# A four-layer graph network on one core: 34 node neighbourhoods gathered in the preparation, casts of h on ScalarE in layer 1's last stage, the third layer's lists made in the second dense pass

## The diff under test

It does four things.

- **Neighbourhoods.** `NEAR_EARLY` = 34 of the node neighbourhoods, those of blocks 64 to 97, are gathered by POOL in the preparation, straight into `near`: three ahead of each of the last four waits for `l0_h`, 22 after the last window. POOL's and ACT's loops are split, so that iterations 64 to 100 issue no `near_got`.
- **Layer 1's last stage.** The two casts of a chunk go to ACT. DVE's work on a chunk is cut into pieces that are interleaved over chunks, so that ACT's cast has other DVE work beside it. The maxima of chunks 0 and 1 no longer wait for x.
- **Lists.** SP loads `edges_T` at the start of the second dense pass, behind the pass's first four loads and a wait for the z pieces, into `big` and no longer into the ring. DVE makes the lists after `update_pair` 0, 1 and 2.
- **Clearing.** DVE clears only the first half of the accumulators, in the pass; POOL clears the rest when the pass is over, ahead of its wait for `r_ready`; layer 4's sums are cleared in 14 parts in the third layer's second cycle. ACT copies the first indices before the last store to `r_table` has landed.

```diff
+NEAR_EARLY = 34
+NEAR_LOOPED = BLOCKS - NEAR_EARLY
+NEAR_A_WAIT = 3
...
-        edges = RING["adj"][:, 0, :, :].rearrange("p h j -> p (h j)").bitcast(I32).rearrange("p (k t) -> p k t", k=2)
+        edges = big[:, 0:2 * EVEN_COLS].bitcast(I32).rearrange("p (k t) -> p k t", k=2)
...
                 for k in range(4):
                     half(0, k, layer != "l1b")
+                if layer == "l1b":
+                    sp.wait_ge(S("piece"), 4 * 2 * CHUNKS)
+                    sp.dma_start(edges, A["edges_T"].rearrange("k p t -> p k t")).then_inc(S("ends_spread"), 16)
...
-                sp.wait_ge(S("adj_used"), DENSE["l1b"] * 2 * BLOCKS + (2 * BLOCKS - 2))
-                sp.dma_start(edges, A["edges_T"].rearrange("k p t -> p k t")).then_inc(S("adj_half0"), 16)
-                sp.wait_ge(S("r_ready"), 2)
+                sp.wait_ge(S("r_ready"), 3)
...
+            def near_early(first, last):
+                for b in range(max(first, NEAR_LOOPED), min(last, BLOCKS)):
+                    nc.gpsimd.indirect_dma_start(out=GRP["near"][:, b, :], out_offset=None, in_=dst_grains,
+                                                 in_offset=bass.IndirectOffsetOnAxis(GRP["near_i"][:, b:b + 1], 0)).then_inc(S("near_got"), 16)
...
                 if free > normed:
+                    if free > CHUNKS - 4:
+                        near_early(near_next, near_next + NEAR_A_WAIT)
+                        near_next += NEAR_A_WAIT
                     pool.wait_ge(S("l0_h"), free)
...
+            near_early(near_next, BLOCKS)
...
-                pool.wait_ge(S("r_ready"), 2)
+                pool.wait_ge(S("adj_used"), 2 * 2 * BLOCKS)
+                nc.gpsimd.memset(big[:, ACC_WORDS:(BLOCKS + 1) * HID], 0.0).then_inc(S("l2_cleared"), 1)
+                pool.wait_ge(S("r_ready"), 3)
...
+                g = slice(c * CH, (c + 1) * CH)
+                act.wait_ge(S("tail_normed"), earlier("tail_normed") + c + 1)
+                nc.scalar.copy(split(D + 1, BLOCKS)[:, g, 0, 0:D], h_sb[:, g, :]).then_inc(S("tail_top"), 1)
+                act.wait_ge(S("tail_rest"), earlier("tail_rest") + c + 1)
+                nc.scalar.copy(split(D + 1, BLOCKS)[:, g, 1, 0:D], TAIL["spare"]).then_inc(S("tail_mid"), 1)
...
+                act.wait_ge(S("r_ready"), 1)
+                for s in range(SLOTS):
+                    indices("l2", 0, s)
                 act.wait_ge(S("r_stored"), 16 * HALF_B)
                 act.sem_inc(S("r_ready"), 1)
-
-                act.wait_ge(S("r_ready"), 2)
-                for s in range(SLOTS):
-                    indices("l2", 0, s)
...
-            for c in range(CHUNKS):
-                add_maxima(c, c % 2, c // 2)
-                centre1(c)
-                if c >= 1:
-                    sources1(c - 1)
-            sources1(CHUNKS - 1)
+            for c in range(2):
+                maxima1(c)
+            dve.wait_ge(S("x_loaded"), 64)
+            centre1(0)
+            for c in range(1, CHUNKS + 1):
+                if c >= 2:
+                    last1(c - 2)
+                sources1(c - 1)
+                if 2 <= c < CHUNKS:
+                    maxima1(c)
+                rest1(c - 1)
+                if c < CHUNKS:
+                    centre1(c)
+            last1(CHUNKS - 1)
...
                 update_pair(0)
-                with dve.Fori(1, HALF_B) as i:
-                    update_pair(i)
-                dve.wait_ge(S("adj_half0"), 16 * (2 * HALF_B + 1))
-                src, dst = edges[:, 0, :], edges[:, 1, :]
+                dve.wait_ge(S("ends_spread"), 48)
                 link(vec.tensor_copy(src_st[:, 0:EVEN_COLS], src))
+                link(vec.tensor_scalar(src, dst, PART.bit_length() - 1, None, ALU.logical_shift_right))
                 dve.sem_inc(S("r_ready"), 1)
...
+                update_pair(1)
+                link(vec.scalar_tensor_tensor(rel_st[:, 0:EVEN_COLS], src, -float(PART), dst, ALU.mult, ALU.add))
...
-                clear("l2", HID)
-                dve.wait_ge(S("r_ready"), 2)
-                vec.memset(L2N["sums"][:, :, :], 0.0).then_inc(S("l3_sum"), 1)
+                update_pair(2)
+                link(vec.memset(big[:, 0:ACC_WORDS], 0.0))
+                with dve.Fori(3, HALF_B) as i:
+                    update_pair(i)
+                dve.sem_inc(S("r_ready"), 1)
+                dve.wait_ge(S("r_ready"), 3)
```

More of the change, by code:

```diff
@@ L658, in _ @@
                                              in_offset=bass.IndirectOffsetOnAxis(MP["cur"][:, c:c + 1], 0)).then_inc(S("map_got"), 16)
+            dst_grains = A["dst"].rearrange("(t e) -> t e", e=GRAINS)
             def gathers0():
[L660 to L671 removed]
+                for first, last, near in ((0, NEAR_LOOPED, True), (NEAR_LOOPED, ADJ_BLOCKS, False)):
+                    with pool.Fori(first, last) as b:
+                        for s in range(DEPTH):
+                            pool.wait_ge(S("l0_idx"), b * DEPTH + (s + 1))
+                            pool.sem_inc(S("pool_begun"), 1)
+                            if s == 0 and near:
+                                nc.gpsimd.indirect_dma_start(out=GRP["near_got"][:, :], out_offset=None, in_=dst_grains,
+                                                             in_offset=bass.IndirectOffsetOnAxis(GRP["near_cur"][:, 0:1], 0)
+                                                             ).then_inc(S("near_got"), 16)
+                            for k in range(SLOT):
+                                nc.gpsimd.indirect_dma_start(
+                                    out=rows0[:, s, k, :], out_offset=None, in_=q_table,
+                                    in_offset=bass.IndirectOffsetOnAxis(idx[:, s, k:k + 1], 0)).then_inc(S(f"l0_rows{s}"), 16)
@@ L778, in _, with indices0 @@
                 nc.scalar.copy(rel_st[:, cols], ps[:, 2 * (t % 2) + 1, 0:width]).then_inc(S("map_done"), 1)
-            def indices0(b, s):
-                if s == 0:
+            def indices0(b, s, near=True):
+                if s == 0 and near:
                     if not isinstance(b, int) or b:
-                        act.wait_ge(S("near_got"), b * 16)
+                        act.wait_ge(S("near_got"), b * 16 + NEAR_EARLY * 16)
                         nc.scalar.copy(GRP["near"][:, bass.ds(b - 1, 1), :].rearrange("p o e -> p (o e)"), GRP["near_got"][:, :])
-                    nc.scalar.copy(GRP["near_cur"][:, :], GRP["near_i"][:, bass.ds(b, 1)])
+                    if not isinstance(b, int) or b < NEAR_LOOPED:
+                        nc.scalar.copy(GRP["near_cur"][:, :], GRP["near_i"][:, bass.ds(b, 1)])
                 nc.scalar.copy(idx[:, s, :], src_st[:, bass.ds(b * (DEPTH * SLOT) + s * SLOT, SLOT)]).then_inc(S("l0_idx"), 1)
@@ L831, in _ @@
                     slot0(b, s)
-            with act.Fori(2, ADJ_BLOCKS) as b:
+            with act.Fori(2, NEAR_LOOPED - 1) as b:
                 act.wait_ge(S("adj_stored"), b * 64 - 64)
@@ L835, in _ @@
                     slot0(b, s)
+            act.wait_ge(S("adj_stored"), (NEAR_LOOPED - 2) * 64)
+            for s in range(2 * SLOTS):
+                slot0(NEAR_LOOPED - 1, s)
+            with act.Fori(NEAR_LOOPED, ADJ_BLOCKS) as b:
+                act.wait_ge(S("adj_stored"), b * 64 - 64)
+                for s in range(2 * SLOTS):
+                    slot0(b, s, False)
             for m in range(ITERS * SLOTS - 2, ITERS * SLOTS):
@@ L1616, in _ @@
                     join2(s, s, 0)
+                dve.wait_ge(S("l2_cleared"), 1)
                 gather_even(0, 0, 0)
@@ L1628, in slot @@
                         gather_even(c * CYCLE + (j - 3), (s - 3) % SLOTS, i + (s - 3) // SLOTS)
+                    if isinstance(c, int) and c == 1 and j < CHUNKS:
+                        ins = vec.memset(L2N["sums"][:, j * CH:(j + 1) * CH, :], 0.0)
+                        if j == CHUNKS - 1:
+                            ins.then_inc(S("l3_sum"), 1)
                 def reduced(w, k):
```

71 lines of the change are left out of this document (31 added, 40 removed).

## What the kernel has to compute

```python
h = jnp.maximum(_layernorm(x), 0.0)
x = x + segment_max(relu(concat([h[dst], h[src] - h[dst]]) @ W1 + b1) @ W2 + b2, dst)   # layer 1
h = jnp.maximum(_layernorm(x), 0.0)
x = x + sage(relu(sage(h)))              # layer 2: sage(h) = segment_mean(h[src], dst) @ W_l + b + h @ W_r
h = jnp.maximum(_layernorm(x), 0.0)
a = scatter_mean(relu(concat([h[src], edge_attr_32]) @ W1 + b1) @ W2 + b2, dst)
x = x + relu(concat([h, a]) @ W3 + b3) @ W4 + b4                                        # layer 3
h = jnp.maximum(_layernorm(x), 0.0)
x = x + segment_sum(h[src], dst)                                                        # layer 4
```

## Where the time went without the edit

| | |
|---|---|
| median of 3 runs | 10420.49 us (10420.1 to 10421.95) |
| the profiled execution: its own time, its span | 10423.67 us, 10421.8 us |
| busy: PE, PEld, DVE, ACT, POOL | 82%, 69%, 61%, 26%, 61% |
| preparation | 0 to 243 us |
| layer 1's loop, until DVE's last scan | 243 to 4430 us |
| layer 1's last stage, until PE has the last pieces | 4430 to 4605 us |
| first dense pass, z pieces, second dense pass | 4605 to 6350 us |
| changeover, until POOL's first wait is over | 6350 to 6390 us |
| layers 3 and 4 | 6390 to 10422 us |

### Its profile

One profiled execution on the slowest core, in us unless ns is written; L12 is line 12 of the kernel. 1 busy time (PEld: TensorE's weight loads), 2 busy tenths in 40 slices (PEclk: granted clock), 3 DMA queues, 4 the chain that ended last, 5 costly groups with the idle time before them and its releaser, 6 DMA issues.

```text
span 10421.8 us, 226283 instructions
## 1 busy us (share of the span) xinstructions
PE 8543.5 (82%) x64328; PEld 7226.6 (69%) x64329; DVE 6400.3 (61%) x13558; ACT 2716.1 (26%) x6375; POOL 6321.9 (61%) x6642
## 2 busy tenths in 40 slices
PE   4877777777777777739999998888888888888888
PEld 3655555555555555539999997777777777777777
DVE  7888888888888888851112224455555555555556
ACT  1444444444444444400001001111111111111110
POOL 3777777777777777730000004777777777777773
PEclk6777777878787877769999997578778778877778
DMA  3555555555555555459999994245555555555557
GB/s 85 161 169 164 170 168 164 169 170 164 166 172 163 164 174 164 157 182 355 356 355 354 378 378 175 66 124 148 148 145 146 147 147 146 147 146 147 146 145 233
DMA packets 916768, 1942.30 MB, mean 186 GB/s; under 512 B 204850, under 2 KB 604736, under 8 KB 865858
## 3 DMA queue, kind: packets, MB, share of 16 engines
q1 hardware_dynamic: 676304, 1603.67, 44.2%
q0 software_dynamic: 213488, 325.21, 13.3%
q10 hardware_dynamic: 26626, 9.63, 0.3%
HBM read 1493.06 MB, written 444.79 MB: 186 GB/s over the span
## 4 chain that ended last, share of the span: by engine, by line
POOL 46%; issue 23%; PE 20%; DVE 5%; DMA 4%; POOLq 1%; ACT 1%; DVEq 0%; ACTq 0%; SPq 0%
POOL rows L669 27%; POOL rows L717 19%; PE ps L2026 16%; DMA rows<-r_table,idx 3%; PE ps L2125 1%; POOL near_got L665 1%; DVE act L1508 1%; PE ps L1899 1%; PE ps L1848 0%; DVE big L1104 0%; POOL big L709 0%; PE ps L1941 0%; DVE oh_hot L1282 0%; DVE oh L1161 0%; PE ps L1998 0%
## 5 line engine op out<-in xcount | busy, mean ns | idle before, releaser
L717 POOL DMA_INDIRECT rows<-r_table,idx x3128 | 2971.4, 950 | 2747.2 <-ACT idx L743 1829.8
L669 POOL DMA_INDIRECT rows<-q_table,idx x3232 | 3061.1, 947 | 985.0 <-issue 983.5
L2026 PE MATMUL ps<-big,ring 128*128 128x195 bf16 (+1 forms) x19208 | 1701.5, 248 | 162.9 <-DVE big L1417 156.1
L2026 PEld LDWEIGHTS ps<-big,ring 128*128 128x128 bf16 x19208 | 1659.0, 98 | 181.7 <-DVE big L1417 100.4
L803 ACT CAST xh<-ps 128x784 f32 (+1 forms) x1616 | 1338.5, 828 | 1380.2 <-PE ps L1941 1344.5
L2103 PE MATMUL ps<-act,oh 128*128 128x128 f32 x6256 | 1205.1, 352 | 579.6 <-DVE big L1605 548.9
L2103 PEld LDWEIGHTS ps<-act,oh 128*128 128x128 f32 x6256 | 1017.8, 247 | 726.0 <-DVE big L1605 645.3
L1508 DVE TENSOR_TENSOR act<-ps,rows 128x512 f32<-128x512 f32 x782 | 540.5, 691 | 1506.0 <-DMA rows<-r_table,idx 1324.3
L1282 DVE TENSOR_TENSOR oh_hot<-ps,codes 128x1568 bf16<-128x1568 f32 x809 | 1426.3, 1763 | 0.0
L874 ACT ACTIVATE act<-act 128x512 f32<-128x512 f32 x782 | 492.3, 630 | 3321.7 <-DVE act L1508 3316.8
L1899 PE MATMUL ps<-big,ohT 128*128 x9708 | 1289.8, 215 | 4.9 <-DVE ohT L1258 4.8
(11 more groups left out here) (307 smaller groups left out, 7585.1 us busy)
## 6 DMA issues: line engine op xcount, KB each, us to landing
ring<-adjacency SPq DMA_DIRECT2D x196, 1792.0 KB, 8.4
big<-adjacency SPq DMA_DIRECT2D x626, 448.0 KB, 7.8
ring<-adjacency SPq DMA_DIRECT2D x196, 1344.0 KB, 8.3
adjacency<-xh SPq DMA_DIRECT2D x202, 896.0 KB
adjacency<-xh SPq DMA_DIRECT2D x202, 672.0 KB
rel_row<-step_rel SPq DMA_DIRECT2D x405, 256.0 KB
scan_table<-big SPq DMA_DIRECT2D x404, 256.0 KB
rows<-q_table,idx POOLq DMA_INDIRECT x3232
```

Of the source, the lines that this page charges most:

```text
L669: nc.gpsimd.indirect_dma_start(out=rows0[:, s, k, :], out_offset=None, in_=q_table, in_offset=bass.IndirectOffsetOnAxis(idx[:, s, k:k + 1] ...
L717: nc.gpsimd.indirect_dma_start(out=rows[:, s, k, :], out_offset=None, in_=r_table, in_offset=bass.IndirectOffsetOnAxis(idx[:, s, k:k + 1], ...
L2026: ins = mm(ps[:, k // 2, 0:3 * width], RING["adj"][:, k // 2, source, :], t[:, source, :, :].rearrange("p k f -> p (k f)"), start=source = ...
```

## On the chip

Faster: a run takes 0.63% less time than it did.

The changed kernel takes 10356.81 us (median of 4 runs, 10353.56 to 10358.23), the kernel before 10421.22 on the same chip: a ratio of 0.9937, 95% interval 0.9922 to 0.9953, 64.4 us less. The profiled execution took 10353.56 us, its span is 10351.7, 70.1 less than the span of before.

| stage, and its end | before | after | difference | predicted |
|---|---|---|---|---|
| preparation and loop, POOL's last gather of rows | 4414.31 | 4375.34 | -38.97 | -38.9 |
| until POOL's first gather of maxima | 20.35 | 21.31 | +0.96 | 0 |
| last stage, PE's first long stretch | 170.22 | 138.79 | -31.43 | -22 |
| first dense pass, DVE's last z piece | 903.31 | 902.35 | -0.96 | 0 |
| second dense pass, DVE's last reduction | 841.83 | 850.18 | +8.35 | +8 |

The account below looks back on a forecast made before the run. POOL's gathers in the two gather loops were taken as the bound. Terms -38.9 - 22 - 11.5 + 8 = -64.4 us against 10423.67 gave 10359, and 10356 for the median, 3.2 lower; range 10338 to 10387.

Parts of the forecast that it names:

- the rival of 5%: Layer 1's loop: PE's products pace it, so the 46.2 us are lost and the late start stays; 10402 us, 5%.
- The late start: Layer 1's loop: 22 gathers behind the last window end 8.3 us late at 1.42 each, costing +7.3 us.
- 46.2: Layer 1's loop: 37 gathers fewer, 1.25 us each, shorten it by 46.2 us before the late start's cost.
- two casts less are 1.31, times 14: Layer 1's last stage: two casts off DVE at some 0.66 us each, over 14 chunks, give -18.4 us.
- at most -24.8: Layer 1's last stage: floor from POOL's last gather at 4567.0, its landing of 2.8 and 10.3 of DVE work: 4580.1.
- the 5.2 of the maxima ahead of x: Layer 1's last stage: maxima of chunks 0 and 1, four operations each, lie ahead of x's arrival: -5.2 us.
- The rival on the clock: Second dense pass: just-in-time loads stop PE repeatedly, granting 1.2 GHz; 17 us more per slow pair, ten give 10526; 2%.
- the rival of 20%: Changeover: POOL's clearing holds up DVE's update from 6351.8 until 6355.3; +3.5 us, total 10360; 20%.
- Hidden: Changeover: POOL's clearing of 6237 words, taken as 5.3 us, costs nothing because 8.7 us hide it.
- the rival of 7%: Layer 1's last stage: every cast handoff stands bare, 28 x 0.73 = 20.4 us eats the casts' gain; 10377, 7%.
- The upper bound: Whole kernel: the terms' slow ends add up to -33.9 us, giving 10387 us.
- +5.6 for a clearing of 14.6 us: Range, changeover part: the slow-end sum's entry if POOL's clearing takes 14.6 us; the changeover term itself says -5.6.

Follow-up runs that it names:

- c_clear_dve: Changed kernel with POOL's clearing of 6237 words given to DVE, behind the last pair of blocks: 10356.73 us, ratio to before 0.9935.
- c_stt: Changed kernel, POOL still clearing, with the pair update's TENSOR_SCALAR left out and the mean's division put into the subtraction: 10355.30 us, ratio 0.9935.
- d_strips: Changed kernel with the edge list loaded in 7 strips, one behind every 6 pairs, lists after pairs 44 to 46: 10350.02 us, ratio 0.9928.
- d_lump_mid: Changed kernel with the edge list loaded in one piece behind pair 23 of the second pass, lists after pairs 26 to 28: 10356.38 us, ratio 0.9936.
- b_casts_dve: Changed kernel with the new interleaved order in layer 1's last stage, but both casts of a chunk on DVE: 10376.37 us, ratio 0.9954.
- b_no_interleave: Changed kernel with both casts on ACT, but DVE's old order within a chunk of layer 1's last stage: 10378.95 us, ratio 0.9956.
- after_again: The changed kernel unaltered, run again on another chip, where the kernel before takes 10437.88 us: 10371.37 us, ratio 0.9937.

## Review

### Why the prediction was right or wrong, point by point

**Neighbourhoods: right.** -38.97 for -38.9, and POOL, not PE, still paces the loop, so the rival of 5% fell. That the two agree to 0.1 is luck. The late start was mis-sized (10.2 us for 8.3, at 1.52 a gather for 1.42). The loop, from its first gather to its last, was 49.2 us shorter (4121.9 for 4171.1), not 46.2; of these 3.0 only 1.3 are slow gathers that the late start spared (17 up to 278 us instead of 24; the working had 1.0 for it). The other 1.7 are gathers a little quicker over the rest of the loop, and by so much the same loop differs between executions: 4120.2 us here from the first gather of rows to the last, 4121.6 to 4121.9 in the four runs `c_clear_dve`, `c_stt`, `d_strips` and `d_lump_mid`.

**Last stage: right in mechanism, mis-sized: -31.4 for -22.** Two steps failed. First, "two casts less are 1.31, times 14" took an operation's share of the old chunk as its price in the new one. The new order also lets independent operations follow each other at 0.54 us instead of 0.66, and the order is worth 0.67 a chunk (`b_casts_dve`). Second, "at most -24.8" took POOL's last gather of maxima, at 4567.0, as fixed. With the new order the 98 gathers took 6.2 us less. The tail of that floor was right: from the last gather at 4522.8, with its landing of some 2.6 us and 10.3 of DVE's work, one comes to 4535.7, and PE's stretch began at 4535.44. So POOL was late next, as said: the tenth chunk and the last took 8.46 and 8.43 us, DVE waiting 0.62 for rows. For the 5.2 of the maxima ahead of x there is a reading for chunk 0 only. DVE's first addition to x comes 4.97 sooner (30.05 us behind the first gather instead of 35.02). Some 3.5 of that are work taken from behind x, chunk 0's four operations and a clearing; for the rest DVE went on sooner, 19.6 us behind the issue of x's load instead of 21.2. Chunk 1's four operations are worth 2.9 more with DVE's old order (`b_no_interleave`); in the new order they are not read apart.

**Second pass: right.** One stop, +8.35 for +8: a stop of 5.84 for 5, and 2.4 of slow products for 2.7, at a granted clock of 0.50. The price was right, and it was avoidable: cut in strips the load costs nothing. The rival on the clock fell: behind that stop PE stopped no more.

**Changeover: the rival of 20% came true, -7.2 for -11.5.** "Hidden" was said of POOL's clearing because 8.7 us lie over its 5.3. That held for POOL. The step that failed is that nothing else was taken to depend on it: DVE's TENSOR_SCALAR, on the path to the last store, stood 3.4 us, and the rival had priced it at 3.5. The remaining 0.9 is that without the hold the first gather follows 9.8 us behind the reduction (`c_clear_dve`), and not the 8.9 that I took from the store's landing in the earlier trace rows. The rule quoted with that rival, of the Trainium skill (SBUF — State Buffer, "Who interferes with whom"), names tensor_scalar and copy among the forms that can take the shared pair, and says that on trn2 tensor_reduce never contends: the trace agrees, with 3.56 and 1.57 us for the first two and 0.29 for TENSOR_REDUCE. The one gather on which the prediction built this rival was not all that the trace of before had to say: a longer clearing on DVE, ahead of it, held no gather (the last section has its line).

**Casts beside other work: right for this order alone.** With the old order both handoffs stand bare (`b_no_interleave`), so the rival of 7% is what would have happened without the interleaving.

**The range: a slip of sign.** The upper bound adds +5.6 for a clearing of 14.6 us, where the changeover's own term says that such a clearing would leave -5.6. With that sign the terms add up to -45.1 and the bound is 10375, not 10387. The measured 10356.81 lies inside either.

### What to carry to other kernels

Cost a reordered stage anew, operation by operation: an order that puts independent instructions next to each other shortens each start, also where nothing is taken off the engine. A transfer that must share a saturated stage goes in pieces that the buffer bridges: here seven of 0.46 MB, one every six pairs of blocks, cost nothing. How large a piece, or how close together, would still be free was not tried. Work that is moved onto an idle engine is hidden only if it leaves its neighbour's instructions alone, so look at which forms run beside it on the path. And when a whole agrees with its forecast, compare the parts: here two misses of 9.4 and 4.3 us hid behind a median that was 0.8 off.

### What the runs showed that was not expected

- POOL and DVE hold each other, it seems, both ways. POOL's clearing held a TENSOR_SCALAR (3.56 us instead of 0.17) and a COPY (1.57 instead of 0.23), and beside DVE's clearing a gather's issue took 2.21 instead of 0.94; TENSOR_TENSOR, SCALAR_TENSOR_TENSOR, TENSOR_REDUCE and RECIPROCAL ran at their usual time beside POOL's clearing. But not every clearing on DVE holds: in the kernel before one of 12672 words, 10.62 us long, held none of the eight gathers that began in it; they took 0.94 or 0.95 us. What sets it apart from the two that held a gather (6237 and 6272 words) stays open. Its line, and one of the gathers beside it:

```profile
6367.95 10.62 DVE L1149 MEMSET big<- 128x12672 f32 x1 [2.71 <-issue]
6372.45 0.95 POOL L717 DMA_INDIRECT rows<-r_table,idx  x1 [0.30 <-issue]
```

- The gathers of maxima fall in step with DVE's chunks. With chunks of 9.84, 9.44 and 9.17 us their mean pitch, once DVE works, is 1.40, 1.34 and 1.31, about a seventh of a chunk; with 7.84 it is 1.31, a sixth. In before, gathers in one chunk took 1.01, 1.10, 1.02, 0.94, 1.28, 1.36 and 1.00 us, and in the next chunk the same within 0.01. Which of DVE's operations delay them was not settled: the casts alone are not it.
- A stop of PE of 2.58 us left the granted clock at 1.00 and the next 98 products at 8.50 us; one of 5.84 was followed by a granted clock of 0.50, and the 98 took 10.83. Nothing between the two was tried.
- The same kernel differs by 15 us between two chips, and nearly all of it is the gather instruction itself: POOL's busy time is 6330.5 us in `after_again` and 6313.3 in the first profile, 17.2 of the 18.9 us between the two executions. The group of the loop's gathers in `after_again`, where the profile above has 3057.8 us and 946 ns, with the same idle time:

```profile
L677 POOL DMA_INDIRECT rows<-q_table,idx x3232 | 3066.0, 949 | 985.6 <-issue 978.9 <-ACT idx L807 6.7
```
